# Expert results returned to x by accumulating transfers, gates carried in the sorted rows, Pool's feature sums by four chunks, and a regrouped prelude

## The edit

Each sorted row grows from 130 to 258 values: SyncE copies the batch's gate row into the rows before they are scattered, and stores gates beside the padding rows, with one more transfer for each expert. VectorE's last operation on a tile multiplies by alpha and by that gate in one instruction. Pool's loop is unrolled; the sums of features into x go by four chunks (128x512 values) instead of one, those of the last two batches before the first tile's store and the others after every second store. The load of the results, VectorE's multiplications and the additions by VectorE and Pool are gone: Pool issues eight transfers that add DRAM rows to x, 512 KB each, one for each group of two times four chunks, and each `mod_statistics` in the attention part waits for the transfer of its group. Of Pool's five prelude operations of the attention part, three move to the start of the expert part and two behind the second slot; ScalarE copies the transposed weights before the deviations instead of after them. The tiles that are loaded share the memory of `rows[0]`.

```diff
-        ROW = D + 2
+        PLAIN = D + 2
+        ROW = PLAIN + D
...
-        spare = m.sb("ex_spare", [P, SPARE, ROW])
+        spare = m.sb("ex_spare", [P, SPARE, PLAIN])
...
-        xs = [xs_all[:, q * ROW:(q + 1) * ROW] for q in range(TQ)]
+        xs = [rows[0][:, q, :] for q in range(TQ)]
...
-        back = [feats[:, q * RING:(q + 1) * RING, :] for q in range(QUARTERS)]
+        by_half = lambda ap: ap.rearrange("p (s g c) d -> p g s (c d)", s=2, c=GC)
...
-                    nc.vector.tensor_scalar(yb[q], yb[q], xs[q][:, ALPHA:ALPHA + 1], None, ALU.mult).then_inc(y_ready, 1)
+                    nc.vector.scalar_tensor_tensor(yb[q], yb[q], xs[q][:, ALPHA:ALPHA + 1], xs[q][:, PLAIN:ROW], ALU.mult, ALU.mult).then_inc(y_ready, 1)
...
-                for q in range(QUARTERS):
-                    dve.wait_ge(returned[q], 16)
-                    for i in range(RING // CPB):
-                        b = q * (RING // CPB) + i
-                        part = back[q][:, i * CPB:(i + 1) * CPB, :]
-                        nc.vector.tensor_tensor(part, part, row_of(k.gb0[:, b, :], CPB), ALU.mult).then_inc(scaled, 1)
-                        if b % 2 == 1:
-                            xb = k.x[:, b * CPB:(b + 1) * CPB, :]
-                            dve.wait_ge(f_added, (b + 1) * CPB)
-                            dve.wait_ge(scaled, b + 1)
-                            nc.vector.tensor_tensor(xb, xb, part, ALU.add)
...
+                layer_rows = k.rows[:]
+                RBO, RB1, RBF2, RB2 = 0, 2, 3, 5
+                nc.gpsimd.tensor_tensor(k.sa1[:], k.sa1[:], layer_rows[:, RBO, 0, :].unsqueeze(1).to_broadcast([P, NB, D]), ALU.add)
+                nc.gpsimd.tensor_tensor(layer_rows[:, RBO, 1:L, :], layer_rows[:, RBO, 1:L, :], layer_rows[:, RB2, 0:L - 1, :], ALU.add)
+                nc.gpsimd.tensor_tensor(layer_rows[:, RB1, :, :], layer_rows[:, RB1, :, :], layer_rows[:, RBF2, :, :], ALU.add)
                 for b in range(NB):
                     pool.wait_ge(number_ready, b + 1)
                     pool.wait_ge(pos_ready, b + 1)
+                    pool.wait_ge(gates_placed[b % 2], 16 * (b // 2 + 1))
                     pool.wait_ge(rows_ready, b + 1)
                     for c in range(CPB):
                         nc.gpsimd.indirect_dma_start(sorted_x, bass.IndirectOffsetOnAxis(ap=pos[b % 2][:, c:c + 1], axis=0),
...
-                def store(q):
+                def store(n):
+                    q = n % TQ
+                    pool.wait_ge(y_ready, n + 1)
                     nc.gpsimd.indirect_dma_start(token_y, bass.IndirectOffsetOnAxis(ap=place[q][:, 0:1], axis=0),
                                                  yb[q], None).then_inc(y_stored[q], 16)
-                with pool.Fori(0, NB) as it:
-                    st.begin(it)
-                    for q in range(TQ):
-                        c = it * CPB + q
-                        fc, xc = (t[:, bass.ds(c, 1), :].squeeze(1) for t in (feats, k.x))
-                        pool.wait_ge(y_ready, it * TQ + q + 1)
-                        st.mark(nc.gpsimd.tensor_tensor(fc, fc, k.gb0[:, bass.ds(it, 1), :].squeeze(1), ALU.mult))
-                        store(q)
-                        st.wait()
-                        nc.gpsimd.tensor_tensor(xc, xc, fc, ALU.add).then_inc(f_added, 1)
-                    st.end()
-                for n in range(NB * TQ, TILES):
-                    pool.wait_ge(y_ready, n + 1)
-                    store(n % TQ)
-                pool.wait_ge(f_added, NCHUNK)
-                for b in range(0, NB, 2):
-                    q, i = divmod(b, RING // CPB)
-                    xb = k.x[:, b * CPB:(b + 1) * CPB, :]
-                    pool.wait_ge(scaled, b + 1)
-                    nc.gpsimd.tensor_tensor(xb, xb, back[q][:, i * CPB:(i + 1) * CPB, :], ALU.add)
+                half_at = lambda t, g: t[:, g * GC:(g + 1) * GC, :]
+                def features_scaled(g):
+                    f = half_at(feats, g)
+                    st.mark(nc.gpsimd.tensor_tensor(f, f, row_of(k.gb0[:, g // HALVES, :]), ALU.mult))
+                def features_added(g):
+                    x = half_at(k.x, g)
+                    st.wait()
+                    nc.gpsimd.tensor_tensor(x, x, half_at(feats, g), ALU.add).then_inc(f_added, 1)
+                for g in range((NB - AHEAD) * HALVES, NB * HALVES):
+                    features_scaled(g)
+                    features_added(g)
+                for n in range(TILES):
+                    store(n)
+                    if n < (NB - AHEAD) * TQ and n % 4 == 0:
+                        features_scaled(n // 4)
+                    if n < (NB - AHEAD) * TQ and n % 4 == 2:
+                        features_added(n // 4)
+                pool.wait_ge(f_added, NB * HALVES)
+                for q in range(TQ):
+                    pool.wait_ge(y_stored[q], 16 * (TILES // TQ))
+                token_halves, x_halves = by_half(token_y[0:NCHUNK * P, :].rearrange("(p c) d -> p c d", p=P)), by_half(k.x[:])
+                for g in range(NB):
+                    nc.gpsimd.dma_start(x_halves[:, g, :, :], token_halves[:, g, :, :], accum_op=ALU.add).then_inc(k.rows_by_pool[g], 16)
...
-                sp.dma_start(sorted_x[E * REGION:E * REGION + NULLS * P, :].rearrange("(j p) d -> p j d", p=P), spare[:, E:SPARE, :]).then_inc(null_stored, 16)
-                sp.wait_ge(null_stored, 16)
+                def gates(b):
+                    if b >= 2:
+                        sp.wait_ge(*reused(b))
+                    sp.dma_start(rows[b % 2][:, :, PLAIN:ROW], row_of(k.gb0[:, b, :], CPB)).then_inc(gates_placed[b % 2], 16)
+                gates(0)
+                gates(1)
+                any_gate = k.gb0[:, 0, :]
+                nulls = sorted_x[E * REGION:E * REGION + NULLS * P, :].rearrange("(j p) d -> p j d", p=P)
+                sp.dma_start(nulls[:, :, 0:PLAIN], spare[:, E:SPARE, :]).then_inc(null_stored, 16)
+                sp.dma_start(nulls[:, :, PLAIN:ROW], row_of(any_gate, NULLS)).then_inc(null_stored, 16)
+                for b in range(2, NB):
+                    gates(b)
+                sp.wait_ge(null_stored, 32)
                 sp.wait_ge(pos_ready, NB + 1)
                 for e in range(E):
                     at = sp.value_load(spare_at[0:1, e:e + 1], min_val=0, max_val=E * REGION - P)
-                    sp.dma_start(sorted_x[bass.ds(at, P), :], spare[:, e, :]).then_inc(padded_stored, 16)
+                    sp.dma_start(sorted_x[bass.ds(at, P), 0:PLAIN], spare[:, e, :]).then_inc(padded_stored, 16)
+                    sp.dma_start(sorted_x[bass.ds(at, P), PLAIN:ROW], any_gate).then_inc(padded_stored, 16)
...
-                sp.wait_ge(padded_stored, 16 * E)
+                sp.wait_ge(padded_stored, 32 * E)
...
-                by_token = token_y[0:NCHUNK * P, :].rearrange("(p c) d -> p c d", p=P)
-                sp.wait_ge(f_added, NCHUNK)
-                for q in range(QUARTERS):
-                    sp.dma_start(back[q], by_token[:, q * RING:(q + 1) * RING, :]).then_inc(returned[q], 16)
...
-        BY_QUEUE, BY_POOL = 16 * (TILES // TQ + 1), 16 * (TILES // TQ)
+        BY_QUEUE, BY_POOL = 16 * (TILES // TQ + 1), 16 * (TILES // TQ + 1)
...
                 def mod_statistics(h):
+                    dve.wait_ge(k.rows_by_pool[h.group], BY_POOL)
                     statistics(nc, x_at(h), stats[h.s], xmv[h.s]).then_inc(mod_stats, 1)
...
+                act.wait_ge(wu_ready, 1)
+                nc.scalar.activation(wT[:, 0:2 * L * D], k.psum[:, 0:2 * L * D], ACT.Copy).then_inc(wu_taken, 1)
                 for s in two:
                     mod_deviation(FIRST[s])
-                act.wait_ge(wu_ready, 1)
-                nc.scalar.activation(wT[:, 0:2 * L * D], k.psum[:, 0:2 * L * D], ACT.Copy).then_inc(wu_taken, 1)
...
-                st.mark(nc.gpsimd.tensor_tensor(k.sa1[:], k.sa1[:], per_batch(RBO, 0), ALU.add))
-                st.mark(nc.gpsimd.tensor_tensor(k.rows[:, RBO, 1:L, :], k.rows[:, RBO, 1:L, :], k.rows[:, RB2, 0:L - 1, :], ALU.add))
-                st.mark(nc.gpsimd.tensor_tensor(k.rows[:, RB1, :, :], k.rows[:, RB1, :, :], k.rows[:, RBF2, :, :], ALU.add))
-                st.done(nc.gpsimd.tensor_tensor(bias_out[:], k.ga1[:], per_batch(RB2, L - 1), ALU.mult))
-                st.done(nc.gpsimd.tensor_tensor(gain_out[:], k.ga1[:], per_batch(RG2, L - 1), ALU.mult))
-                for a, f, then in slots(pool, st):
+                for turn, (a, f, then) in enumerate(slots(pool, st)):
                     slot(a, f, then)
+                    if turn == 1:
+                        st.done(nc.gpsimd.tensor_tensor(bias_out[:], k.ga1[:], per_batch(RB2, L - 1), ALU.mult))
+                        st.done(nc.gpsimd.tensor_tensor(gain_out[:], k.ga1[:], per_batch(RG2, L - 1), ALU.mult))
```

(27 more changed lines are left out.)

## The program it belongs to

```python
# experts: gb is one row of 128 for each batch
h = _layernorm(x) * (1 + cb) + sb
feats = h.reshape(-1, d)
eid = argmax(feats @ centroids.T, axis=1)
xhat = (feats - mu) * rsqrt(var + EPS)
for e in range(E):
    mask = (eid == e)[:, None]
    h = xhat * gamma[e] + beta[e]
    y = feats + relu(h @ w1[e] + b1[e]) @ w2[e] + b2[e]
    alpha = sigmoid(feats @ centroids[e])[:, None]
    out = out + mask * (alpha * y + (1.0 - alpha) * feats)
x = x + gb * out          # = x + gb * feats + gb * alpha * (relu(...) @ w2[e] + b2[e])
# attention, layers l = 0, 1, 2
h = _layernorm(x) * (1 + ca) + sa
q, k, v = h @ Wq[l] + bq[l], ...   # q and k go through omega[l] and exponentials
```

## Baseline

| what | value |
|---|---|
| time, median of 3 runs | 1881.47 us (1878.41 to 1882.19) |
| time of the profiled execution | 1888.82 us |
| span of the profiled execution | 1887.0 us |
| TensorE matmul busy | 1592.5 us (84%) |
| VectorE busy | 1470.1 us (78%) |
| ScalarE busy | 941.8 us (50%) |
| Pool busy | 760.0 us (40%) |
| TensorE / VectorE / Pool busy between 480 and 520 us | 38.76 / 34.20 / 36.15 us of 40 |
| the same between 520 and 560 us | 13.25 / 26.71 / 19.99 us of 40 |
| the same between 560 and 600 us | 18.35 / 27.69 / 16.97 us of 40 |

### One profiled run, no edit

The page is one execution under the profiler, slowest core; times in us unless marked ns, Lnnn a source line. Parts: engine busy times, 40 slices in busy tenths (PEclk is TensorE's granted clock), DMA queues, the critical chain, the costliest instruction groups (busy, mean ns, idle before and its releaser), DMA issues.

```text
span 1887.0 us, 66255 instructions
## 1 busy us (share of the span) xinstructions
PE 1592.5 (84%) x28008; PEld 1165.0 (62%) x28009; DVE 1470.1 (78%) x3894; ACT 941.8 (50%) x1970; POOL 760.0 (40%) x744
## 2 busy tenths in 40 slices
PE   5777456299936999999999999999999999999763
PEld 4344345189924776667777777666667667666542
DVE  3788665369866888888888888888988888988864
ACT  2677566356612444544444444444544444444373
POOL 0577725579952223323412421522522422332355
PEclk9888755599977999999999999999999999999976
DMA  6620011122230000000000000000000000000437
GB/s 186 152 86 1 0 42 38 47 58 64 64 116 2 3 3 8 9 3 9 9 3 4 13 3 3 14 3 3 14 3 3 12 5 3 9 8 3 105 97 229
DMA packets 87467, 67.71 MB, mean 36 GB/s; under 512 B 22400, under 2 KB 79232, under 8 KB 86432
## 3 DMA queue, kind: packets, MB, share of 16 engines
q1 hardware_dynamic: 64576, 38.59, 7.5%
q0 software_dynamic: 7680, 17.38, 2.7%
q10 hardware_dynamic: 14944, 7.82, 1.5%
HBM read 39.55 MB, written 29.45 MB: 37 GB/s over the span
## 4 chain that ended last, share of the span: by engine, by line
PE 50%; DVE 12%; ACT 4%; issue 2%; DVEq 0%; DMA 0%; POOL 0%; another core or an unknown queue 0%; POOLq 0%; ACTq 0%
PE psum L1957 8%; PE psum L1882 8%; PE psum L1851 4%; PE psum L1860 4%; PE psum L1920 2%; PE psum L1926 2%; PE psum L1928 2%; PE psum L1874 2%; PE psum L1839 2%; PE psum L1930 2%; PE psum L1929 2%; PE psum L1940 2%; PE psum L1867 2%; PE psum L1921 2%; PE psum L1832 1%
## 5 line engine op out<-in xcount | busy, mean ns | idle before, releaser
L1751 POOL TENSOR_TENSOR at_xres<-at_xn,attn_rows 128x512 f32<-128x512 f32 x32 | 40.9, 1279 | 403.7 <-DVE at_xn L388 403.7
L1882 PE MATMUL psum<-attn_w,at_qa 128*128 128x128 f32 x1536 | 199.6, 284 | 0.0
L1882 PEld LDWEIGHTS psum<-attn_w,at_qa 128*128 128x128 f32 x1536 | 181.7, 194 | 5.8 <-issue 0.5
L1957 PE MATMUL psum<-at_vT,attn_w 128*128 128x512 f32 x384 | 179.1, 609 | 6.8 <-ACT at_vT L1696 5.9
L1542 DVE TENSOR_SCALAR at_kb<-at_kf,const 128x512 f32<-128x512 f32 x192 | 175.1, 972 | 0.0
L1756 POOL TENSOR_TENSOR at_xn<-at_sqk,attn_rows 128x512 f32<-128x512 f32 x48 | 63.6, 1325 | 201.0 <-DVE at_sqk L388 201.0
L1548 DVE STREAM_TRANSPOSE at_vb<-at_vT 32x512 uint32<-32x512 uint32 x192 | 134.7, 701 | 1.9
L1668 ACT ACTIVATE at_qa<-at_qf,const 128x512 f32<-128x512 f32 x192 | 127.5, 712 | 1.6
L1712 ACT ACTIVATE at_qa<-psum,attn_bf 128x512 f32<-128x512 f32 x192 | 122.0, 678 | 10.2 <-PE psum L1957 5.1
L1564 DVE TENSOR_TENSOR at_weights<-psum,const 128x1024 f32<-128x1024 f32 x96 | 115.5, 1204 | 11.1 <-PE psum L1851 11.0
L381 ACT ACTIVATE at_rstd<-at_mv,const 128x4 f32<-128x4 f32 x96 | 28.1, 292 | 184.1 <-DVE at_mv L369 183.9
(11 more groups left out here) (318 smaller groups left out, 4025.2 us busy)
## 6 DMA issues: line engine op xcount, KB each, us to landing
ex_xs<-sorted_x SPq DMA_DIRECT2D x80, 65.0 KB
ti_rows<-tile_rows SPq DMA_DIRECT2D x8, 640.0 KB
x<-in_L_attn_x ACTq DMA_DIRECT2D x8, 512.0 KB, 8.5
tile_rows<-in_L_attn_x SPq DMA_DIRECT2D x8, 512.0 KB
ex_feats<-token_y SPq DMA_DIRECT2D x4, 1024.0 KB, 7.9
tile_y<-ti_rows SPq DMA_DIRECT2D x16, 192.0 KB
out<-x ACTq DMA_DIRECT2D x12, 256.0 KB
expert_w<-in_L_ffn_w SPq DMA_DIRECT2D x1, 2048.0 KB, 9.5
```

The source lines that it names most:

```text
L1882: last = mm(bank(f.s, 1)[:, c * D:(c + 1) * D], hidden[f.s][:, t, c * P:(c + 1) * P], k.w2[:, f.l, t, :], start=(t == 0 and c == 0), stop= ...
L1957: mm(bank(f.s, c), k.w1[:, f.l, c * P:(c + 1) * P], hT[f.s][:], start=True, stop=True).then_inc(hid_ready, 1)
```

## Timing with the edit

Change in run time: +0.33%.

The changed kernel takes 1887.11 us (median of 19 runs, 1883.79 to 1891.98) beside 1881.47 us before (19 runs, 1874.82 to 1891.26). The ratio is 1.0033, with a 95% interval of 1.0022 to 1.0045: 4 to 8.5 us slower, where 18.5 us faster was forecast. Stages can be.

A forecast was written before the change was run, and what follows sets the result against it. Serial work behind the loop, the prelude, and Pool without slack in the tile loop were taken as bounds; 15 + 3.5 + 6 - 5 - 1 = 18.5 us off 1881.5 gave 1863 us, range 1853 to 1877.

The forecast's parts named there:

- 15 us off behind the loop: Between tile loop and attention: eight Pool transfers replace 27.2 us of serial load, scaling and additions, removing about 15 us.
- Pool ends near 550 us: Behind the loop: Pool issues eight transfers at 0.96 to 1.5 us each and so ends near 550.
- only the first group must have landed when attention starts: Start of attention: it needs only the first group's transfer; the others have tens of microseconds.
- the forecast's bounds of 0.96 to 1.5: Behind the loop: us per Pool transfer, if one costs about what an indirect store costs.
- The prediction's case for the other side: Accumulating transfers over 4 us each to issue or landing slowly, wide additions holding up VectorE: 1888 us; slower, chance 0.07.
- its other half: Tile loop, part of the 1888 us case: the 128x512 additions hold up VectorE.
- 0.1 us off each of 56 tiles: Tile loop: Pool needs less per tile by four chunks, VectorE and TensorE bound it; about 6 us off.
- 3.5 us off: Attention's prelude: without Pool's work and with ScalarE's copy first, TensorE gets the weights 3 to 4 us earlier.
- 1 us on for two Pool operations: Attention part: two Pool operations that move into it add 1 us.
- 5 us on for eight more transfers of SyncE: SyncE's queue ahead of the tile loads: eight more padding transfers at 0.6 us add about 5 us.

## Looking back

### Why the prediction was wrong

**The main cause: the end of the expert block waits until all of Pool's own transfers have landed.** The forecast had 15 us off behind the loop, on the step that Pool ends near 550 us and that "only the first group must have landed when attention starts". That step failed. Each group's statistics do wait only for their own transfer, but ahead of them all engines meet at the end of the block, and this holds them until the last of the 4 MB has landed: the transfers move until 568.5 us and the attention part starts at 573.4. From the last result's store to attention's first operation it is 31.6 us, against 36.2 before, so 4.5 us were gained and not 15. With this wait alone left out, attention started 25.4 us earlier and the kernel took 1864.1 us instead of 1887.7. With the wait kept and seven of the eight transfers issued behind it, it started at 556.1 and the kernel took 1869.2 us, where the same chip gave 1882.9 for the kernel before. The wait's fixed cost does not explain it: the same edit in the kernel before, where no transfer of Pool is under way, shortened the crossing by 5.4 us and took the time from 1882.9 to 1880.3, with an interval that does not exclude no change. Some 18 us of the changed kernel's time are thus the landing, and this is more than what the forecast and the result are apart behind the loop. That the kernel without the wait comes so near the 1863 us forecast is in part luck, since its loop is as long as the changed kernel's and not shorter as forecast.

Two smaller misjudgements sit in the same term. The eight transfers occupied Pool for 9.0 us, 1.13 each and within the forecast's bounds of 0.96 to 1.5. But the DMA engines moved them at about 205 GB/s, half the 430 GB/s of the plain loads that they replace, so 4 MB were under way for 21 us instead of 10. The new transfers also go in pieces of 2 KB a row where the loads had 8 KB, and come from Pool; whether the addition, the pieces or the queue makes them slower was not tried. The prediction's case for the other side ended at 1888 us, close to the 1887.1 measured, but not by its mechanism: it wanted over 4 us for each issue, or first statistics that wait for slow landing, and with the end-of-block wait left out these waited 1.96 us. Only its other half, the wide additions that hold up VectorE in the loop, came true.

The Trainium skill (DMA: Bandwidth & Descriptors, section "SWDGE vs HWDGE vs iDMA") states that a transfer that accumulates can be issued from GpSimd alone. No run here tried another engine; by that rule the new return path is bound to the one queue whose transfers this end of block waits for, while the plain loads of before were SyncE's.

**The tile loop got longer instead of shorter.** The forecast took 0.1 us off each of 56 tiles, 6 us, since Pool would need less per tile by four chunks and VectorE and TensorE would bound the loop. Pool did stop bounding it, but eight tiles went from 16.76 to 17.82 us. From the first transpose to the last store it is 160.6 and 161.5 us in two profiles against 155.7. What failed is the step from Pool's load to the period. Of the 0.1 us a tile some came: through most of the loop two tiles took 4.02 us, where Pool's queue had made them 4.16. But the code of VectorE, ScalarE and TensorE is a loop over eight tiles, and at its turn, where it begins anew, they stand still (VectorE for 1.74 us in one turn of the changed kernel, 0.92 in one of the kernel before). Before, Pool was the last to finish and hid most of this: the stores around a turn came 2.2 us apart instead of 2.08. With Pool faster they come 3.0 to 3.1 us apart, and the tile behind the turn takes 2.72 us, where it takes 1.58 without the sums. On that tile VectorE's last operation took 1.48 us beside Pool's wide one of 1.28, and 0.35 alone. So against Pool's pace of before each tile gained 0.07 us, and the turn, which had added 0.1 us to eight tiles, added 1.7. Without any sums eight tiles of the changed kernel take 16.04 us, 0.8 of it the turn. The turn was read from the traces, and no run altered it.

With single chunks put back, eight tiles took 17.10 us, first transpose to last store 158.7, and the kernel 1882.7 us. There Pool is the slowest again and hides the turn (2.3 us). The 0.34 us above the 16.76 of before are mostly in its own multiplication, 0.52 us instead of 0.46 where it overlaps VectorE's multiplication by alpha and the gate, and 0.46 at the turn, where it doesn't. That points to a conflict of the two; it was not tried alone. Wider rows and the unrolled queue of Pool show no cost of their own: behind the last feature sum a tile takes 1.90 us with both in place, as in the kernel before.

**The prelude gained what was forecast, and the moved sums took it back.** The forecast was 3.5 us off, and 1 us on for two Pool operations that move behind the second slot (a slot is attention's work on four chunks in one layer). From attention's start to TensorE's first product of an input, 14.4 us became 9.5 and 10.7 in two profiles. ScalarE copied the weights 1.5 us after attention's start, not 5.3. But the two operations of 2.5 us each met VectorE's four operations of 128x512 on the keys, which went from 3.3 to 7.5 us, and the first two slots together from 46.1 to 51.0 and 50.8 us. The term was in the sum, the size was off: 1 us where the two slots grew by 4.7 to 4.9. With the two operations put back ahead of the first slot, the first two slots took 46.8 us and the kernel 1882.9 instead of 1887.7.

The Trainium skill (SBUF — State Buffer, section "SBUF: two separate sides") states that VectorE, in a two-port performance mode or with two inputs in SBUF (then only against an operation of GpSimd that reads SBUF), and GpSimd share one port pair, that an instruction holds it whole, and that the other waits. The rows agree: VectorE's multiplication of 128x6 took 2.35 us beside Pool's 128x1024 before, and 0.17 us once nothing of Pool ran beside it; and in the tile loop VectorE's last operation on a tile, which multiplies two tiles in SBUF, took 1.48 us beside Pool's 128x512 and 0.35 alone. They agree less plainly for VectorE's bias addition, which started late beside the wide sums (idle 1.08 us before it against 0.46) and reads one of its inputs from PSUM.

**The padding was over-priced.** The forecast put 5 us on for eight more transfers of SyncE. The 16 take from 360.95 to 377.1 us, hardly longer than the 15.58 us of the eight before, so what costs there is not the transfer. From the first of them to the first load it is 17.8 to 18.3 us in six profiles with 16 transfers, and 17.6 and 17.7 in two with eight: about 0.5 us, where 5 were forecast.

**The sum.** About 0.5 on ahead of the loop, 5.3 on in it, 4.5 off behind it, and between 0.5 off and 1.2 on from attention's start to its third slot (68.7 us before, 68.2 and 69.9 after) make 1 to 2.5 us on. Measured are 5.6, with 4 as the lower bound. The 1.5 to 5 us that are missing can't be placed: the same instructions of the rest of attention ran in 1087.7 and 1095.7 us in two profiles of the changed kernel, and in 1091.6 us in that of the kernel before.

### What to carry to other kernels

Before a transfer is made asynchronous, look at every point where all engines meet between its issue and its use, and ask what that point waits for: here it undid a semaphore for each group, and with seven of eight transfers issued behind it the kernel took 1869.2 us instead of 1887.7. Fewer and larger operations on an engine off the critical path can cost the engines on it more than many small ones, even when their sum is less, and an engine that sets the pace hides the gaps of the others: take its work away and they show, here 3.1 us at each turn of a loop instead of 2.2. And an operation moved out of an idle stretch has to be priced by what it meets in the new place, not by its own length.

### What the runs showed of the hardware

Transfers that add to SBUF, issued by Pool in pieces of 2 KB, moved 205 GB/s, and SyncE's plain loads of the same 4 MB, in pieces of 8 KB, moved 430. The end of a block took 5.8 us from VectorE's last operation to its next with nothing of Pool's under way, and 0.38 us without its wait on Pool's transfers. Issuing eight accumulating transfers occupied Pool for 9.04 us and one for 1.20, but without that wait the other engines were already at work in the next block 3.1 us after the first was issued. Beside Pool's operations VectorE's took longer: one of 128x6 2.35 us instead of 0.17, one of 128x128 with two inputs in SBUF 1.48 instead of 0.35, and four of 128x512 7.5 with two 128x1024 operations of Pool among them instead of 3.3 without these.
